# Second layer's softmax denominators: GpSimd sums four fills of probabilities, TensorE reduces the sum

## Chip, cores and metric

The kernel runs on all 8 cores of one Trainium2 chip, each core computing one of the 8 sequences (512 tokens, 128 features) with no traffic between cores. The metric is the device time in microseconds of the slowest core.

## The reference

Every core computes `x = x + block(layernorm(x))` four times: a first transformer block with windowed attention and a dense feed-forward part (with its own norms and residuals inside), a mixture of 8 experts with the best two of each token, a second windowed attention that also adds a small global attention, and a last linear mixture of 8 experts. The change is in how the second windowed attention is computed:

```
scores = einsum('bhnd,bhmd->bhnm', q, k) * scale          # 16 heads of 8 features
local_mask = (j <= i) & (abs(i - j) <= 128)
attn_local = softmax(where(local_mask, scores, -inf))
out_local  = einsum('bhnm,bhmd->bhnd', attn_local, v)
```

All products are taken from float32 data.

## The kernel before

**One order for all engines.** The text `ORDER` is a list of steps, such as `exp(1,2,3)`. Each engine (TensorE `pe`, ScalarE `act`, VectorE `dve`, GpSimd `pool`) walks the whole list and issues, in that order, the steps it has a function for (`run`). So a step's place in the list is its place in the queue of each engine that takes part, and nothing overtakes. `done(step)` gives the value that the step's semaphore has once the step is through, and all waits are written with it. There is no planner at run time. The SyncE queue only loads the weights at the start and stores four tiles at the end.

**Attention.** A layer L has 512 queries in four tiles J of 128. For each tile there are two passes. The first, `max(L,J,f)` for f = 0 to 5, forms score blocks on TensorE (L524, L532, L536) in banks 0 and 1, and VectorE takes their maxima (L976). `max_high` and `max_split` (L983, L988, VectorE) turn a tile's maxima into a pair of float16 values, and `max_rows` (TensorE L546, ScalarE L763) puts these into the rows of the queries, so that the second pass subtracts them in the matmul. The second pass is cut into fills: three for tile 0, five for tiles 1 to 3. For each fill `exp(L,J,i)` forms transposed scores on TensorE (L564, L569) in bank 2 or 3, and ScalarE writes their exponentials into the tile `probs`, a ring of three buffers of 128x512 float32 (L827). Then `pv(L,J,i)` (L588) multiplies each fill twice: with the values (`v_blocks`) and with a matrix of ones and zeros (`own_sum`), four 32-column blocks side by side. The first product accumulates the output of tile J in columns 0 to 127 of bank 4 or 5, the second its softmax denominators in columns 128 to 255. A full fill has 512 columns in each of the two halves. `recip` (L993) and `divide` (L998) on VectorE finish the attention of a tile. ScalarE may write a fill only when `pv` of the fill three before is done.

**After attention, per tile.** `out` (L605, L607) projects, `residual`, `tile_stats`, `tile_aggr` (VectorE L1006, L1010, L1015) give the moments, `rstd_tile` (GpSimd L1207, L1208) the inverse deviation, `norm_tile` (L922) and `turn_tile` (L612) the normed and turned tile, `features_tile` (ScalarE) its copies, and `last_low` (GpSimd L1284) the low half of its float16 pair. `logits`, `best`, `below`, `which`, `chosen`, `gate_exp`, `gate_sum`, `gate_recip`, `gate_mix`, `gates` form the gates on TensorE, VectorE and ScalarE (L1060 to L1093). `expert(j,half)` (L724, L730) forms four experts of a tile, `gated` (VectorE L1164 to L1170), `weighed` (ScalarE L869) and `joined` (GpSimd L1293) weigh and add them.

**Mixture of the first layer.** For each half H of the tokens and each expert e: `moe_up` (L668), `moe_tanh` (L851), `moe_gate` (L1102), `hidden_high` (ScalarE L763), `hidden_low` (GpSimd L1253), `moe_down` (L684), `moe_scale` (L1113). GpSimd also splits weights into float16 pairs (`split_m1`, `split_m2`, `split_we`: L1236 to L1238; `bias_pair`: L1265 to L1268), forms the base of the first residual (`base`, L1223), the key blocks of the fourth head group (`blocks_pool`, L1229) and the residual with the output bias (`x2`, L1279). Outputs of `moe_down` alternate between two banks, so `moe_down(1,2)` waits for `moe_scale(1,0)`.

## Time and profile before

| | us |
|---|---|
| median of 3 runs | 153.7 |
| lowest and highest | 152.07, 154.5 |
| the profiled execution | 152.12 |
| its span on the slowest core (core 4) | 150.3 |
| spans of the 8 cores | 147.1 to 150.3 |
| busy: TensorE, VectorE, ScalarE, GpSimd | 124.5, 116.9, 85.9, 82.2 |

The span runs from the first to the last instruction of a core; 1.8 us of the profiled execution lie around it. Instructions of several engines overlap, so the busy times do not add up to the span. A matmul's end is modelled, so where matmuls follow one another their starts are the better clock.

### The profile page before, as it was taken

The numbers are of one execution on the slowest core, as the hardware profiler recorded it, in microseconds if no ns is written. First come the engines' busy times: TensorE is split into PE (matmuls) and PEld (weight loads), VectorE is DVE, ScalarE is ACT, GpSimd is POOL, SyncE is SP. The second block draws the span as 40 slices with busy tenths as digits, with TensorE's granted clock in tenths as the row PEclk, the third lists the DMA queues.
The fourth block names the chain that finished last, engine by engine and source line by source line (L and its number), as shares of the span: only waits on it lengthen the run. The fifth ranks groups of instructions, "written<-read, shape, count | busy, mean of one in ns | idle before, by whom it ended". The sixth has DMA issues, their size and how long they took to land.

```text
span 150.3 us, 5882 instructions; the slowest of 8 cores (147.1 to 150.3 us)
## 1 busy us (share of the span) xinstructions
PE 124.5 (83%) x2444; PEld 89.7 (60%) x2444; DVE 116.9 (78%) x356; ACT 85.9 (57%) x195; POOL 82.2 (55%) x131
## 2 busy tenths in 40 slices
PE   4969994879998996599887749878998999999930
PEld 1343452556776884389775648554686688885510
DVE  4338989789684766998979995898889695787882
ACT  2114926788545544756676725894898747644430
POOL 2672657483999988799775835571004031312460
PEclk9999999999999999999999996999999999999996
DMA  4799970000000000000000000000000000000002
GB/s 88 194 217 294 384 235 9 7 4 4 9 4 0 4 4 0 0 4 0 0 7 0 0 0 4 0 0 4 4 4 4 4 4 4 4 0 4 0 0 72
DMA packets 2894, 5.95 MB, mean 40 GB/s; under 512 B 426, under 2 KB 1706, under 8 KB 2604
## 3 DMA queue, kind: packets, MB, share of 16 engines
q1 hardware_dynamic: 2164, 5.09, 11.9%
q10 hardware_dynamic: 704, 0.49, 1.3%
q8 instruction: 19, 0.31, 0.8%
q14 instruction: 7, 0.06, 0.1%
HBM read 5.32 MB, written 0.26 MB: 37 GB/s over the span
## 4 chain that ended last, share of the span: by engine, by line
PE 59%; DVE 12%; POOL 10%; issue 6%; DMA 5%; ACT 5%; SPq 0%; DVEq 0%; ACTq 0%
PE banks L588 11%; PE banks L564 6%; PE banks L524 5%; DMA in_front<-w_front 5%; PE banks L684 5%; PE banks L668 4%; POOL moe_hidden_pair L1253 4%; PE banks L730 3%; DVE maxima L976 3%; PE banks L472 3%; PE banks L744 2%; ACT k_blocks L802 2%; PE banks L569 2%; PE banks L607 2%; PE banks L536 2%
## 5 line engine op out<-in xcount | busy, mean ns | idle before, releaser
L976 DVE TENSOR_REDUCE maxima<-banks 128x3 f32<-128x480 f32 (+1 forms) x48 | 27.6, 590 | 2.7 <-PE banks L536 1.5
L827 ACT ACTIVATE probs<-banks 128x512 f32<-128x512 f32 (+1 forms) x36 | 19.9, 582 | 9.9 <-PE banks L588 4.8
L1253 POOL TENSOR_TENSOR moe_hidden_pair<-moe_hidden,moe_hidden_pair 128x512 f16<-128x512 f32 x16 | 18.7, 1174 | 9.6 <-ACT moe_hidden_pair L763 9.4
L524 PE MATMUL banks<-k_blocks,k_q_rows 96*32 96x480 f16 (+2 forms) x256 | 18.2, 304 | 2.0 <-DVE maxima L976 0.9
L1229 POOL TENSOR_SCALAR k_blocks<-k_q_rows,in_small 96x256 f16<-96x256 f16 x16 | 7.6, 488 | 17.6 <-ACT k_q_rows L763 17.6
L588 PE MATMUL banks<-probs,v_blocks 128*32 128x128 f32 (+3 forms) x448 | 17.1, 236 | 0.0
L684 PE MATMUL banks<-m_pair,moe_hidden_pair 128*128 128x128 f16 x192 | 13.7, 225 | 3.9 <-DVE acc L1113 2.9
L588 PE MATMUL banks<-probs,own_sum 128*32 128x64 f32 (+3 forms) x448 | 16.8, 234 | 0.0
L684 PEld LDWEIGHTS banks<-m_pair,moe_hidden_pair 128*128 128x128 f16 x192 | 12.1, 101 | 6.0 <-DVE acc L1113 3.9
L1207 POOL TENSOR_SCALAR ve<-mv 128x2 f32<-128x2 f32 (+1 forms) x16 | 3.2, 199 | 21.6 <-DVE mv L1015 16.9
L668 PE MATMUL banks<-ft_pair,m_pair 128*128 128x256 f16 x96 | 13.0, 279 | 2.0 <-DVE moe_hidden L1102 2.0
L564 PE MATMUL banks<-k_q_rows,k_blocks 104*128 104x128 f16 (+3 forms) x224 | 13.6, 199 | 1.2 <-ACT k_q_rows L763 1.2
L763 ACT ACTIVATE k_q_rows<-banks 96x512 f16<-96x512 f32 (+1 forms) x20 | 11.4, 587 | 4.5 <-PE banks L472 2.2
L564 PEld LDWEIGHTS banks<-k_q_rows,k_blocks 104*128 104x128 f16 x224 | 11.0, 98 | 4.8 <-issue 3.2
L763 ACT ACTIVATE moe_hidden_pair<-moe_hidden 128x512 f16<-128x512 f32 x16 | 10.1, 629 | 6.5 <-PE banks L684 4.9
L851 ACT ACTIVATE moe_tanh<-banks 128x512 f32<-128x512 f32 x16 | 9.4, 595 | 5.0 <-PE banks L668 4.9
L1102 DVE SCALAR_TENSOR_TENSOR moe_hidden<-moe_tanh,banks 128x512 f32<-128x512 f32 x16 | 10.9, 679 | 1.7 <-ACT moe_tanh L851 0.8
L802 ACT ACTIVATE k_blocks<-k_q_rows,in_small 96x256 f16<-96x256 f16 x28 | 11.8, 500 | 0.5 <-DVE k_q_rows L958 0.4
L588 PEld LDWEIGHTS banks<-probs,own_sum 128*32 128x32 f32 x448 | 12.0, 110 | 0.0
L588 PEld LDWEIGHTS banks<-probs,v_blocks 128*32 128x32 f32 x448 | 10.7, 110 | 1.8 <-ACT probs L827 0.2
L524 PEld LDWEIGHTS banks<-k_blocks,k_q_rows 96*32 96x32 f16 x256 | 6.9, 94 | 7.9 <-issue 3.6
L668 PEld LDWEIGHTS banks<-ft_pair,m_pair 128*128 128x128 f16 x96 | 9.3, 102 | 3.7 <-issue 1.3
(170 smaller groups left out, 308.9 us busy)
## 6 DMA issues: line engine op xcount, KB each, us to landing
in_m<-w_m SPq DMA_DIRECT2D x2, 1024.0 KB, 13.6
in_dense<-w_dense SPq DMA_DIRECT2D x1, 612.0 KB, 10.8
in_we<-w_we SPq DMA_DIRECT2D x1, 512.0 KB, 16.4
in_second<-w_second SPq DMA_DIRECT2D x1, 328.0 KB, 15.9
in_front<-w_front SPq DMA_DIRECT2D x1, 322.0 KB, 7.3
in_masks<-w_masks SPq DMA_DIRECT2D x1, 264.0 KB, 11.2
in_rope<-w_rope SPq DMA_DIRECT2D x1, 256.0 KB, 8.0
in_rope<-w_rope ACTq DMA_DIRECT2D x1, 256.0 KB, 10.3
```

Of the source, the lines that this page charges most:

```text
L524: pe.matmul(b[KB * j:KB * (j + 1), WIN * n0:WIN * (n0 + n)].rearrange("p (a b c) -> p a b c", a=n, c=KB), kq[0:PAIR, hg, 1, KB * qb:KB * ( ...
L564: pe.matmul(b[:, col:col + q], kd[0:ROWS, hg, PADB + kb].rearrange("p h k -> p (h k)"), kq[0:ROWS, hg, 1, P * J + q0:P * J + q0 + q], star ...
L588: mm = pe.matmul(b[KB * hg:KB * (hg + 1), P * half + q0:P * half + q0 + q], w, probs[:, n_fill % 3, col:col + q], start=(i == 0 and at == ...
L668: mm = pe.matmul(pair(2 + u % 2)[:, m], m1p[:, a, at:at + P], fp3[:, b, tok(H)], start=(n == 0), stop=(n == 2))
L684: mm = pe.matmul(bank(u % 2)[:, P * j:P * (j + 1)], hp[:, u % 2, a, m, P * j:P * (j + 1)], m2p[:, b, 2 * e + m], start=(m == 0 and n == 0) ...
L763: return act.activation(o, i, ACT.Copy)
L802: ins = act.activation(kd[0:PAIR, g, PADB + NBH * H:PADB + NBH * (H + 1), h, :], kq[0:PAIR, g, 0, tok(H)].rearrange("p (b k) -> p b k", k=KB),
L827: act.activation(probs[:, n_fill % 3, 0:n], bank(2 + n_fill % 2)[:, 0:n], ACT.Exp, scale=SCALE).then_inc(s_exp, 1)
L851: act.activation(mth[:, u % 2], pair(2 + u % 2), ACT.Tanh, scale=0.5 / WSCALE).then_inc(s_mth, 1)
L976: dve.tensor_reduce(mx[:, J, PB * f:PB * f + n], bank(n_fill % 2)[:, 0:WIN * n].rearrange("p (a b) -> p a b", a=n), AX.X, ALU.max).then_in ...
L1102: dve.scalar_tensor_tensor(hs[:, u % 2], mth[:, u % 2], 1.0, pair(2 + u % 2), ALU.add, ALU.mult).then_inc(s_hs, 1)
L1253: pool.tensor_tensor(hp[:, u % 2, 1], hs[:, u % 2], hp[:, u % 2, 0], ALU.subtract).then_inc(s_hlo, 1)
```

## The change

Four things change. First, for tiles 1 to 3 of the second layer, `pv` drops the product with `own_sum` for fills 0 to 3. Second, GpSimd gets nine steps `summed(1,J,i)`, i = 1 to 3: the first adds fills 0 and 1, the others add fills 2 and 3 to it, each 128x512 float32, into one of two buffers. After fill 4 (whose product with `own_sum` stays) TensorE waits for the third sum and adds four matmuls of 128 columns with it. Third, the ring of probabilities has four buffers instead of three, and ScalarE additionally waits for the sums before it overwrites a fill that they read. Fourth, the whole `ORDER` is replaced by another one, in both layers.

```diff
+SUM_LAYERS = (1,)
+RING = 4
+def in_sum(L, J, i):
+    return L in SUM_LAYERS and J > 0 and i < 4
...
-        probs = sb("probs", [P, 3, 512])
+        probs = sb("probs", [P, RING, 512])
+        summed = sb("probs_summed", [P, 2, 512])
...
-                    for half in range(2):
+                    for half in range(1 if in_sum(L, J, i) else 2):
...
+                if last and in_sum(L, J, 0):
+                    pe.wait_ge(s_sum, done("summed", L, J, 3))
+                    for hg in range(HG):
+                        mm = pe.matmul(b[KB * hg:KB * (hg + 1), P:2 * P], ones, summed[:, J % 2, P * hg:P * (hg + 1)],
+                                       start=False, stop=True, skip_group_check=True)
...
-                if n_fill >= 3:
-                    act.wait_ge(s_pv, done("pv", *FILLS[n_fill - 3]))
+                if n_fill >= RING:
+                    before = FILLS[n_fill - RING]
+                    act.wait_ge(s_pv, done("pv", *before))
+                    if in_sum(*before):
+                        act.wait_ge(s_sum, done("summed", *before[:2], max(before[2], 1)))
...
+            def summed_(L, J, i):
+                n = done("exp", L, J, i) - 1
+                pool.wait_ge(s_exp, n + 1)
+                o = summed[:, J % 2]
+                if i == 1:
+                    ring = done("exp", L, J, 0) - 1
+                    pool.wait_ge(s_exp, ring + 1)
+                    if done("summed", L, J, 1) > 6:
+                        pool.wait_ge(s_pv, max(done("pv", *f) for f in FILLS if f[1] == J - 2 and f[0] == L))
+                    ins = pool.tensor_tensor(o, probs[:, ring % RING], probs[:, n % RING], ALU.add)
+                else:
+                    pool.wait_ge(s_sum, done("summed", L, J, i - 1))
+                    ins = pool.tensor_tensor(o, o, probs[:, n % RING], ALU.add)
+                ins.then_inc(s_sum, 1)
```

The parts of the two orders that the prediction speaks of, for one engine each (steps of other engines left out):

```
TensorE, from tile 2's last fill on
before: pv(1,2,4) turn_tile(4,1) exp(1,3,1) exp(1,3,2) logits(1) expert(0,0) out(1,2) exp(1,3,3) exp(1,3,4)
        pv(1,3,0..4) turn_tile(4,2) expert(0,1) logits(2) expert(1,0) out(1,3) expert(1,1) expert(2,0)
        turn_tile(4,3) logits(3) expert(2,1) expert(3,0) expert(3,1)
after:  exp(1,3,0) exp(1,3,1) pv(1,2,4) turn_tile(4,1) exp(1,3,2) exp(1,3,3) logits(1) out(1,2) expert(0,0)
        expert(0,1) exp(1,3,4) pv(1,3,0..2) turn_tile(4,2) pv(1,3,3) pv(1,3,4) logits(2) expert(1,0) out(1,3)
        expert(1,1) expert(2,0) expert(2,1) turn_tile(4,3) logits(3) expert(3,0) expert(3,1)
GpSimd, second layer
before: blocks_pool(1,1,3) rstd_tile(4,0) x2(1) last_low(0) rstd_tile(4,1) last_low(1) rstd_tile(4,2) last_low(2)
after:  blocks_pool(1,1,3) x2(1) summed(1,1,1) summed(1,1,2) x2(0) summed(1,1,3) rstd_tile(4,0) summed(1,2,1)
        summed(1,2,2) summed(1,2,3) rstd_tile(4,1) last_low(0) summed(1,3,1) summed(1,3,2) rstd_tile(4,2)
        summed(1,3,3) last_low(1) last_low(2)
GpSimd, first mixture
before: hidden_low(1,1) rstd(3,0) hidden_low(1,2) hidden_low(1,3) x2(0) hidden_low(1,4)
after:  hidden_low(1,1) hidden_low(1,2) rstd(3,0) hidden_low(1,3) hidden_low(1,4)
VectorE, first mixture
before: moe_gate(1,2) half_stats(3,0) which(0,3) half_aggr(3,0) chosen(0,3) gate_sum(0,2) moe_gate(1,3)
        gate_sum(0,3) gate_recip(0,2) norm(3,0) gate_mix(0,2) gate_mix(0,3) gate_recip(0,3) gates(0,2) gates(0,3)
        moe_scale(1,0) moe_gate(1,4)
after:  moe_gate(1,2) half_stats(3,0) gate_mix(0,2) gate_mix(0,3) moe_gate(1,3) half_aggr(3,0) gates(0,2)
        gate_recip(0,3) moe_gate(1,4) gates(0,3) norm(3,0) moe_scale(1,0)
VectorE, first layer
before: max_split(0,0) rope_q(1) rope(1,0) rope(1,1) max(0,1,0) low_k(1) low_q(1) max(0,1,1) rows_dve(0,1,1)
after:  rope_q(1) rope(1,0) max_split(0,0) rope(1,1) low_k(1) low_q(1) max(0,1,0) max(0,1,1) max(0,1,2)
        rows_dve(0,1,1)
GpSimd, first layer
before: blocks_pool(0,0,3) base(1) bias_pair blocks_pool(0,1,3) split_m1(1)
after:  blocks_pool(0,0,3) split_m1(1) bias_pair blocks_pool(0,1,3) split_m2(1) rstd_tile(1,0) base(1)
```

## Rows read from the trace of the kernel before

**Rows 1.** Busy time by stretch, core 4: columns are named in the first line.
```profile
core 4: us, PE busy (x) PEld busy (x) DVE busy (x) ACT busy (x) POOL busy (x), PEclk, DMA share, GB/s
80.00:90.00 10.00, 6.07 (x67) 5.02 (x64) 9.71 (x32) 5.24 (x12) 6.08 (x7) 0.97 0.00 0
90.00:95.00 5.00, 5.00 (x48) 3.95 (x46) 3.15 (x9) 3.17 (x8) 2.31 (x2) 0.71 0.01 3
...
115.00:120.00 5.00, 5.00 (x82) 3.20 (x80) 4.02 (x10) 3.91 (x9) 0.00 (x0) 1.00 0.01 3
120.00:125.00 5.00, 5.00 (x186) 4.09 (x189) 4.20 (x11) 2.85 (x7) 1.70 (x4) 1.00 0.01 3
125.00:130.00 5.00, 5.00 (x175) 4.38 (x168) 2.91 (x11) 3.16 (x7) 0.96 (x3) 1.00 0.01 3
130.00:135.00 5.00, 5.00 (x150) 4.41 (x150) 4.21 (x22) 2.56 (x7) 1.17 (x3) 1.00 0.02 3
```

**Rows 2.** Spans and granted clock of two cores.
```profile
core 2: 147.2 us, clock 0.986
...
core 4: 150.3 us, clock 0.979
```

**Rows 3.** TensorE in order of time, tile 3's `pv` (first fill, next step's start).
```profile
133.34 0.43 PE L588 MATMUL banks<-probs,v_blocks 128*32 128x128 f32 x8
133.59 0.40 PE L588 MATMUL banks<-probs,own_sum 128*32 128x128 f32 x8
...
135.83 0.33 PE L612 MATMUL banks<-in_ident,nrm 128*128 128x128 f32 x1
```

**Rows 4.** GpSimd in order of time: operations near in kind or size.
```profile
25.89 2.19 POOL L1268 TENSOR_TENSOR be_pair<-in_be,be_high 2x1024 f16<-2x1024 f32 x1
...
93.04 1.16 POOL L1253 TENSOR_TENSOR moe_hidden_pair<-moe_hidden,moe_hidden_pair 128x512 f16<-128x512 f32 x1 [1.70 <-ACT moe_hidden_pair L763]
...
122.08 0.55 POOL L1208 TENSOR_TENSOR rs<-ve,minus_half 128x1 f32<-128x1 f32 x1
122.61 0.73 POOL L1279 TENSOR_TENSOR x2b<-acc,in_second 128x256 f32<-128x256 f32 x1
124.75 0.43 POOL L1284 TENSOR_TENSOR ft_pair<-ft,ft_pair 128x128 f16<-128x128 f32 x1 [1.41 <-ACT ft_pair L763]
...
137.82 0.46 POOL L1293 TENSOR_TENSOR h<-moe_tanh 128x128 f32<-128x128 f32 x1 [0.68 <-ACT moe_tanh L869]
```

**Rows 5.** ScalarE in order of time: exponentials of tile 1 and tile 3.
```profile
117.21 0.58 ACT L827 ACTIVATE probs<-banks 128x512 f32<-128x512 f32 x1
...
134.11 1.08 ACT L827 ACTIVATE probs<-banks 128x512 f32<-128x512 f32 x2 [1.97 <-PE banks L588]
```

**Rows 6.** All engines in order of time, gates of the first mixture.
```profile
84.62 2.30 POOL L1253 TENSOR_TENSOR moe_hidden_pair<-moe_hidden,moe_hidden_pair 128x512 f16<-128x512 f32 x2 [0.47 <-ACT moe_hidden_pair L763]
84.71 2.24 DVE L1086 SCALAR_TENSOR_TENSOR mix<-hit,gate_exp 128x8 f32<-128x8 f32 x2
...
86.89 0.71 POOL L1279 TENSOR_TENSOR x2b<-acc,in_second 128x256 f32<-128x256 f32 x1
86.94 0.82 DVE L1093 TENSOR_SCALAR cw<-mix,gate_sum 128x8 f32<-128x8 f32 x2
87.87 0.61 DVE L1113 SCALAR_TENSOR_TENSOR acc<-banks,cw,x 128x128 f32<-128x128 f32 x2
...
88.53 0.84 PE L684 MATMUL banks<-m_pair,moe_hidden_pair 128*128 128x128 f16 x12 [2.53 <-DVE acc L1113]
```

**Rows 7.** One line's instructions, L1086: shortest, median and longest in ns.
```profile
L1086 DVE SCALAR_TENSOR_TENSOR mix<-hit,gate_exp x8: 207/270/1187, 61.5 to 142.8; 128x8 f32<-128x8 f32 x8
```

**Rows 8.** VectorE in order of time, first layer's second half.
```profile
23.35 0.65 DVE L976 TENSOR_REDUCE maxima<-banks 128x3 f32<-128x480 f32 x1
...
23.92 0.98 DVE L946 TENSOR_TENSOR k_q_pairs<-k_q,k_q_pairs 128x256 f16<-128x256 f32 x1
...
24.83 1.25 DVE L950 TENSOR_TENSOR k_q_pairs<-k_q,k_q_pairs 128x256 f16<-128x256 f32 x1
```

More of the change, by code:

```diff
@@ L84 @@
 ORDER = """
[L85 to L87 removed]
+    clear_keys begin warm(0) half_stats(0,0) half_aggr(0,0) half_stats(0,1) rstd(0,0) warm(1) half_aggr(0,1)
+    rstd(0,1) norm(0,0) turn_half(0,0) features(0,0) base(0) norm(0,1) project(0,0) rope_k(0) warm(2) rope_q(0)
```

163 lines of the change are left out of this document (82 added, 81 removed).

## The prediction

> **What bounds the kernel now.** I read the busy time by stretch first. From 115 to 135 us, the second layer's attention, TensorE is busy 5.00 of every 5 us at the full clock, VectorE 15.3 of 20 (4.02 + 4.20 + 2.91 + 4.21), GpSimd only 3.8 [rows 1]. So in that stretch TensorE's queue sets the time, and GpSimd is nearly free. The reader should see that this does not hold elsewhere: from 80 to 90 us VectorE is busy 9.71 of 10 and TensorE 6.07 [rows 1]. Next, the cores: the slowest spans 150.3 us at a mean clock of 0.979, another 147.2 at 0.986 [rows 2], and the slowest had a granted clock of 0.71 between 90 and 95 us, after TensorE's poorly filled 80 to 90 [rows 1]. That is a part of the time at 1.2 instead of 2.4 GHz; the 3.1 us between the two cores bound what it costs. Last, the order of time around the places that the change touches.
>
> **The products that go.** Tile 3's five fills run without a break from 133.34 to 135.83 [rows 3], 2.49 us for ten halves, 0.25 each; the first half confirms it (133.59 - 133.34). In each of tiles 1 to 3 four of the halves with ones go and one, on the sum, comes: three net, nine in all, 9 x 0.25 = 2.2 us. They lie wholly on TensorE's queue, which is full there. Bounds: 2.2 if TensorE stays the limit, 0 if something else takes over, which is costed below. **Gain 2.2.**
>
> **The adds.** No 128x512 float32 add of GpSimd stands in the trace. The nearest: the same shape with float16 out takes 1.16, 128x256 float32 0.73, 128x128 float32 0.46 [rows 4]. The last two extended (0.46 + 3 x 0.27) give 1.27; four times the smallest, 1.84, is the other end. I take 1.28. Nine are 11.5 us. In one queue they stand with `x2(0)` (0.73), the powers of three `rstd_tile` (0.55 each, L1208) and one `last_low` (0.43) [rows 4]: 11.5 + 0.7 + 1.7 + 0.4 = 14.3 us. The queue can begin when tile 1's second exponential ends, 117.21 + 0.58 = 117.8 [rows 5], so its last add could end at 132.1 if it never idled. TensorE now leaves tile 3's `pv` at 135.8 and would then leave it near 133.6. The sum is thus about 1.5 us early, with nothing spare for idling: each add follows its exponential, and the `rstd_tile` and `last_low` queued behind the adds feed `turn_tile(4,2)`, which now stands in the middle of tile 3's fills, and `expert(0,0)`. For the last tile alone, the wait is at most one add and the last four matmuls after the fourth exponential (1.28 + 0.25), less the fifth exponential and its `pv` that were needed anyway (about 0.54 each, half of the pair in [rows 5], and 0.5 [rows 3]): 0.5 us; at least 0. For tiles 1 and 2 other TensorE work stands between. **Loss 0.3** (0 to 1.5, if `turn_tile(4,2)` waits for one more add).
>
> **The ports.** `gate_mix`, two VectorE instructions of 128x8 elements, took 2.24 us for the pair at 84.71, and ended together with the two GpSimd subtractions that ran from 84.62 for 2.30 [rows 6]; their usual duration is 0.27 [rows 7]. So VectorE instructions with two inputs from SBUF stand still while GpSimd reads. The Trainium skill states it as an exclusive lock (SBUF — State Buffer, section "SBUF: two separate sides"): a VectorE operation with two SBUF inputs and a GpSimd operation that reads SBUF cannot overlap, and the later one blocks fully; these rows agree. Between 117 and 133 us GpSimd goes from a fifth busy to nearly full. Eight such VectorE steps lie there: `max_split` of tiles 2 and 3, and `below`, `chosen`, `gate_mix` of two tiles. Each can lose up to 0.9 (1.12 - 0.27, half of the pair less the usual). The six of the gates feed nothing urgent; the two `max_split` release the next tile's exponentials. Taken at a third of 0.9 each, **loss 0.6** (0 to 2.5, below). The maxima themselves read PSUM and have one input.
>
> **The ring.** ScalarE's fourth buffer removes waits such as the 1.97 us before 134.11 [rows 5]. ScalarE is busy 12.5 of these 20 us [rows 1] and TensorE was full while it waited, so I cost it at nothing; without it ScalarE would wait for the adds too.
>
> **The new order.** Three places can be read.
>
> First mixture: in the old order `gate_mix` stands behind `moe_gate(1,3)` and meets two GpSimd subtractions; `gates` then meets `x2(0)` (0.82 beside 0.71), `moe_scale(1,0)` starts at 87.87, and TensorE has idled 2.53 when `moe_down(1,2)` starts at 88.53 [rows 6]. In the new order `gate_mix` comes before `moe_gate(1,3)`, `x2(0)` is moved out to the second layer, and what stands last ahead of `moe_scale(1,0)` is `norm(3,0)`, whose `rstd(3,0)` now waits behind `hidden_low(1,2)` (1.16 more, [rows 4]). So the 2.24 + 0.82 leave the end of that queue, at most 2.5 (the idle time) comes back, and the 1.16 goes against it: 2.5 - 1.2 = **gain 1.3** (0 to 2).
>
> First layer: `low_k(1)` and `low_q(1)` no longer stand behind the maximum of 23.35, 0.65 us [rows 8]; they took 0.98 and 1.25 beside `bias_pair` and may meet it still. **Gain 0.5** (-0.3 to 0.7). `base(1)` and `split_m1(1)` change places on GpSimd; `split_m1(1)` now runs in the gap before `bias_pair`, where the queue waited for its weights. I cost this at nothing; if the weights come late, it shifts `bias_pair`.
>
> Second layer's end: `expert(0,1)` and `expert(2,1)` move ahead on TensorE. The amount of work stays, and the last chain (tile 3's `recip` to `expert(3,1)`) starts when its `pv` ends. I take nothing (-0.5 to 0.5). All other moves, many dozens, I cannot price singly: -1 to 1 together, taken as nothing.
>
> **Sum**, against the profiled execution: 2.2 - 0.3 - 0.6 + 1.3 + 0.5 = 3.1 us, so 152.1 - 3.1 = 149.0. That execution was among the fastest of its kind; the median shown is 153.7, from which the same sum gives 150.6. I name the middle, **149.8**.
>
> **Rivals.**
>
> *The adds move the limit to VectorE.* If each of the eight two-input steps pays its 0.9, that is 7.2 us on VectorE. It idles 4.7 of the 20 us there [rows 1], so 2.5 come on the path instead of 0.6, and if the order brings nothing (the 1.8 above), the sum is 2.2 - 0.3 - 2.5 = -0.6. The time is 152.7, or with the median's offset up to 154.3. For it: the trace has the blocking in plain sight. Against: VectorE's share from 125 to 130 is 2.91 of 5, so the idle time is where tile 2's fills are. The same result comes from a milder form, the reordering costing what the products give. This is what full weight on the lock rule would give; by the sum above it costs 0.6.
>
> *GpSimd's queue becomes the limit, and the kernel slower.* The place is the third sum of each tile, with `rstd_tile` and `last_low` queued behind. The decisive number is the duration of one add: the queue overtakes TensorE from (1.5 / 9) + 1.28 = 1.45 us on. To be over 2% slower than now it must be late by some 6.1 us, which is (6.1 + 1.5) / 9 + 1.28 = 2.1 us per add. A two-input GpSimd operation of 2.19 is in the trace, with 1024 elements per row [rows 4]; at that price 9 x 0.91 - 1.5 = 6.7 us late, 149.8 + 6.7 = 156.5. Against: at 512 elements the trace has 1.16. VectorE's own instructions blocking the adds would have to supply the rest.
>
> *The low clock goes.* If TensorE is better filled before 90 us, the slowest core keeps 2.4 GHz there, as the core with 147.2 did [rows 2]. Of the 3.1 us between the cores about 2 would then come on top: 147.8.
>
> *The change does less than it says*: TensorE's ones products are hidden anyway because TensorE waits for ScalarE in between. Rows at 5.00 of 5 busy speak against it, though ends are modelled; this is within the first rival.
>
> **Chances.** The sum as forecast 0.48, with its own range 147.9 to 151.6; the low clock gone besides 0.10; the products' gain eaten up (first rival and its milder form) 0.29; GpSimd's queue 0.13. The range that leaves out no more than 2 in 10 reaches from 147.2 to 153.6. A change of 2%, about what a measurement of this kernel can tell, puts the bound at 150.6 from the median shown. Faster by more: two thirds of the forecast's 0.48 and all of 0.10, together 0.43. Slower by more: most of GpSimd's 0.13 and a little of the first rival, 0.14. The rest, 0.43, is within 2%. The forecast's centre lies just over the bound.
>
> **What would show it.** For the products: the `own_sum` matmuls at L588 fall by 84 (28 per tile), and 12 appear on the sums; TensorE's time from tile 1's first fill to tile 3's last falls by about 2. For the adds: their mean, 1.28, and whether TensorE's row with the sums has idle time before it that ends in a GpSimd add. For the ports: `max_split` and the gates' steps near 1 us instead of 0.2 to 0.3. For the order: `moe_scale(1,0)` starting about 1.3 earlier relative to `moe_gate(1,2)`, and the pair `gate_mix` no longer 2.24. For the clock: the slices near 90 us. The forecast is wrong if the add takes more than 1.45, if TensorE is idle by more than 1 us between 115 and 135, or if the first 60 us change by more than 1.

## The result, and the profile after

The changed kernel takes 158.17 us (median of 10, 157.94 to 161.96) against 153.88 (median of 10, 151.62 to 155.15) for the kernel before: a ratio of 1.038, with a 95% interval of 1.034 to 1.043. It is slower, and outside the forecast's range of 147.2 to 153.6. The profiled execution took 158.16. From here on a comparison leaves out an execution in which one die's cores ran over 1% longer than the other's at a lower clock, or which took over 1.5% more than the quickest of its kernel.

The head of its page: span, busy times, and the granted clock in 40 slices.

```profile
span 156.4 us, 5611 instructions; the slowest of 8 cores (151.7 to 156.4 us)
...
PE 126.9 (81%) x2300; PEld 88.8 (57%) x2300; DVE 123.8 (79%) x356; ACT 85.1 (54%) x195; POOL 92.9 (59%) x140
...
PEclk9977999569999999999999999999999999999996
```

TensorE has less to do and is busy 2.4 us longer, and two stretches, from 8 to 16 and from 27 to 35 us, ran below the full clock. Nothing of the change's main part, the sums, is at work there. The slices near 90 us, at a low clock before [rows 1], are full now.

Busy time by stretch, core 4 (columns in the first line):

```profile
core 4: us, PE busy (x) PEld busy (x) DVE busy (x) ACT busy (x) POOL busy (x), PEclk, DMA share, GB/s
...
10.00:15.00 5.00, 5.00 (x17) 3.09 (x16) 2.35 (x5) 0.75 (x2) 3.53 (x5) 0.66 0.95 257
20.00:30.00 10.00, 6.16 (x77) 3.99 (x75) 9.44 (x15) 3.11 (x9) 6.96 (x7) 0.85 0.14 56
30.00:40.00 10.00, 7.51 (x226) 4.98 (x224) 7.46 (x14) 6.17 (x15) 4.28 (x7) 0.80 0.01 4
...
90.00:95.00 5.00, 4.29 (x46) 3.06 (x43) 4.83 (x17) 3.60 (x7) 3.87 (x5) 1.00 0.00 0
...
130.00:135.00 5.00, 4.95 (x128) 4.14 (x126) 3.58 (x14) 3.37 (x11) 4.51 (x6) 1.00 0.01 3
```

The *offset* of a step is its end in one kernel less its end in another. Core 4 before against core 4 after: `rope_q(0)` +1.9, `max_split(0,0)` +5.4, `max_split(0,1)` +7.2, `moe_scale(1,0)` +6.5, `moe_scale(1,7)` +4.5, `recip(1,2)` +4.1, `recip(1,3)` +5.5, the last `gated` +5.6. So 7 us are lost before 40 us, 2.7 come back by the end of the first mixture, and 1.4 more go between tile 2 and tile 3 of the second layer. Core 4 of the kernel before is a late reference, as it lost clock itself near 90 us: it ends 3.1 after its own core 6, which lost none, and 1.7 of these lie between `moe_scale(1,0)` and `moe_scale(1,7)`. Against core 6 of before, core 4 of the changed kernel ends 8.7 late, and only 1.1 comes back between `max_split(0,1)` and `moe_scale(1,7)`.

**The start.** VectorE and TensorE before, core 4:

```profile
5.62 0.60 DVE L922 TENSOR_SCALAR nrm<-xin,mv,rs 128x128 f32<-128x128 f32 x2 [1.21 <-POOL rs L1208]
8.34 0.29 DVE L910 BATCH_NORM_STATS2 st<-xin 128x6 f32<-128x128 f32 x1 [2.12 <-DMA xin<-x_dram]
...
9.29 0.67 PE L451 MATMUL banks<-features,in_front 128*128 128x256 f32 x2 [1.45 <-ACT features L771]
9.80 0.59 PE L452 MATMUL banks<-features,in_front 128*128 128x256 f32 x2
```

and after:

```profile
7.14 0.29 DVE L929 BATCH_NORM_STATS2 st<-xin 128x6 f32<-128x128 f32 x1 [2.30 <-DMA xin<-x_dram]
...
7.83 0.57 DVE L941 TENSOR_SCALAR nrm<-xin,mv,rs 128x128 f32<-128x128 f32 x2
...
8.55 0.41 PE L451 MATMUL banks<-in_ident,nrm 128*128 128x128 f32 x2 [1.40 <-DVE nrm L941]
9.70 0.89 PE L461 MATMUL banks<-features,in_front 128*128 128x256 f32 x2 [0.75 <-ACT features L787]
10.39 1.06 PE L462 MATMUL banks<-features,in_front 128*128 128x256 f32 x2
11.24 1.06 PE L463 MATMUL banks<-features,in_front 128*128 128x256 f32 x2
12.10 1.06 PE L464 MATMUL banks<-features,in_front 128*128 128x256 f32 x2
```

`norm(0,0)` used to run first and the statistics of the second half came behind it. In the new order the statistics, which wait for a transfer until 7.14, stand ahead of the norm. It starts 2.2 us later, TensorE stands idle in two pieces (1.40 and 0.75), and its projection then falls to the lower level: 0.85 from 10.39 to 11.24 and 0.86 on to 12.10, instead of 0.43. Over the eight cores `norm(0,0)` starts at 6.16 to 9.05 us, where before it was 5.09 to 5.93.

**At 25 us.** VectorE, GpSimd and TensorE after, core 4:

```profile
25.02 2.11 POOL L1287 TENSOR_TENSOR be_pair<-in_be,be_high 2x1024 f16<-2x1024 f32 x1
25.07 2.35 DVE L961 TENSOR_TENSOR k_q<-rope_t 128x256 f32<-128x256 f32 x1
...
27.34 0.16 DVE L1007 SCALAR_TENSOR_TENSOR maxima_pairs<-maxima,maxima_pairs 128x16 f16<-128x16 f32 x1
...
27.55 0.27 PE L556 MATMUL banks<-in_identh,maxima_pairs 128*8 128x128 f16 x1 [3.48 <-DVE maxima_pairs L1007]
```

`rope(1,0)`, one instruction with two inputs from SBUF, began 0.05 us after `bias_pair`'s subtraction and took 2.35 us instead of 0.4. `max_split(0,0)` stands behind it now, and TensorE waits 3.48 us for that. The Trainium skill (SBUF — State Buffer, section "SBUF: two separate sides") calls this an exclusive lock that is held for the whole instruction; these rows agree, with a price of 1.9 us for one VectorE instruction.

The two places are linked. What each core of this execution shows (granted clock: the lowest of its 5 us stretches):

| core | clock, 10 to 20 us | `rope(1,0)`, us | TensorE idle before `max_rows(0,0)`, and its start | clock, 25 to 45 us | span |
|---|---|---|---|---|---|
| 0 | 0.77 | 1.01 | 3.71, 27.08 | 0.59 | 155.3 |
| 1 | 0.50 | 2.35 | 3.48, 30.01 | 0.66 | 155.9 |
| 2 | 1.00 | 0.42 | 1.20, 22.36 | 0.66 | 151.7 |
| 3 | 0.66 | 1.70 | 2.49, 27.98 | 1.00 | 153.0 |
| 4 | 0.66 | 2.35 | 3.48, 27.55 | 0.61 | 156.4 |
| 5 | 1.00 | 0.41 | 1.20, 22.73 | 0.50 | 154.4 |
| 6 | 1.00 | 0.41 | 1.20, 22.60 | 0.53 | 154.4 |
| 7 | 0.50 | 1.63 | 2.42, 29.27 | 0.67 | 155.3 |

The five cores whose clock fell at the start are the five whose `rope(1,0)` met `bias_pair`: the subtraction starts at 24.7 to 27.5 us, and `rope(1,0)` moves from before it (21.8 to 22.2 on cores 2, 5 and 6) to beside it. Yet these three too lost clock at 25 us, and on cores 5 and 6 `low_q(1)`, which comes later, took 2.34 beside the subtraction. I call such a stretch at 1.2 GHz a *spell*. The clock lost in one (the shortfall from 1.00, summed over its stretches) is 1.7 us for core 4's first (10 to 15 us at 0.66) and 3.5 for its second (20 to 30 at 0.85, 30 to 40 at 0.80). What a spell costs differs with the place: in the kernel before, near 90 us, 1.7 between `moe_scale(1,0)` and `moe_scale(1,7)` on each of the four cores that had one.

**The first mixture**, VectorE after:

```profile
91.02 0.57 DVE L1105 SCALAR_TENSOR_TENSOR mix<-hit,gate_exp 128x8 f32<-128x8 f32 x2
...
94.41 0.60 DVE L1132 SCALAR_TENSOR_TENSOR acc<-banks,cw,x 128x128 f32<-128x128 f32 x2
```

and TensorE at `moe_down(1,2)`:

```profile
95.07 0.84 PE L700 MATMUL banks<-m_pair,moe_hidden_pair 128*128 128x128 f16 x12
```

The pair `gate_mix` takes 0.57, not 2.24 [rows 6]. The idle 2.53 before `moe_down(1,2)` is gone.

**The sums.** All of them, core 4, by line (shortest, median, longest in ns; first and last start):

```profile
L1318 POOL TENSOR_TENSOR probs_summed<-probs_summed,probs x6: 1260/1266/1278, 123.1 to 138.7; 128x512 f32<-128x512 f32 x6
L1315 POOL TENSOR_TENSOR probs_summed<-probs x3: 1270/1272/1281, 121.7 to 134.2; 128x512 f32<-128x512 f32 x3
```

GpSimd, VectorE and TensorE in order of time around the last one:

```profile
138.69 1.27 POOL L1318 TENSOR_TENSOR probs_summed<-probs_summed,probs 128x512 f32<-128x512 f32 x1
138.75 1.28 DVE L941 TENSOR_SCALAR nrm<-x,mv,rs 128x128 f32<-128x128 f32 x1
...
140.09 0.33 PE L628 MATMUL banks<-in_ident,nrm 128*128 128x128 f32 x1 [1.08 <-DVE nrm L941]
...
141.04 0.40 PE L605 MATMUL banks<-probs_summed,own_sum 128*32 128x128 f32 x8
```

The last product with a sum has no idle time before it: no sum was late. But the sum at 138.69 held up `norm_tile(4,2)`, which began 0.06 later and took 1.28 instead of its usual 0.34, and `turn_tile(4,2)`, which stands inside tile 3's fills, waited 1.08 for it.

### The profile page after: what moved, and what is told of

Same layout as the page of the kernel before. It is cut to its first block, busy times and chain, and to the rows that moved or that the text cites. A ratio compares the mean times of both kernels' runs of the same rounds, so it can differ in the third digit from the quotient of the medians.

```text
span 156.4 us, 5611 instructions; the slowest of 8 cores (151.7 to 156.4 us)
## 1 busy us (share of the span) xinstructions
PE 126.9 (81%) x2300; PEld 88.8 (57%) x2300; DVE 123.8 (79%) x356; ACT 85.1 (54%) x195; POOL 92.9 (59%) x140
## 3 DMA queue, kind: packets, MB, share of 16 engines
q1 hardware_dynamic: 2164, 5.09, 11.4%
## 4 chain that ended last, share of the span: by engine, by line
PE 48%; DVE 19%; POOL 10%; issue 9%; ACT 6%; DMA 4%; ACTq 1%; POOLq 0%; DVEq 0%
PE banks L599 7%; PE banks L534 6%; PE banks L574 5%; DMA xin<-x_dram 4%; DVE nrm L941 4%; PE banks L700 4%; DVE maxima L995 3%; POOL rs L1227 3%; PE banks L482 2%; PE banks L684 2%; PE banks L760 2%; ACT k_blocks L818 2%; PE banks L646 2%; PE banks L579 2%; POOL moe_hidden_pair L1272 1%
## 5 line engine op out<-in xcount | busy, mean ns | idle before, releaser
L995 DVE TENSOR_REDUCE maxima<-banks 128x3 f32<-128x480 f32 (+1 forms) x48 | 27.1, 591 | 4.5 <-PE banks L546 3.4
L534 PE MATMUL banks<-k_blocks,k_q_rows 96*32 96x480 f16 (+2 forms) x256 | 19.9, 320 | 3.0 <-issue 1.3
L599 PE MATMUL banks<-probs,v_blocks 128*32 128x128 f32 (+3 forms) x448 | 15.8, 239 | 0.0
L574 PE MATMUL banks<-k_q_rows,k_blocks 104*128 104x128 f16 (+3 forms) x224 | 14.2, 202 | 0.6 <-ACT k_q_rows L779 0.4
L700 PEld LDWEIGHTS banks<-m_pair,moe_hidden_pair 128*128 128x128 f16 x192 | 11.5, 98 | 3.7 <-DVE acc L1132 2.1
L599 PE MATMUL banks<-probs,own_sum 128*32 128x128 f32 (+3 forms) x280 | 11.6, 242 | 0.0
L546 PE MATMUL banks<-in_masks 128*32 128x192 bf16 (+1 forms) x144 | 11.3, 252 | 0.0
L684 PEld LDWEIGHTS banks<-ft_pair,m_pair 128*128 128x128 f16 x96 | 8.6, 98 | 4.1 <-issue 1.5
```

What stands on the lines that cost most here:

```text
L534: pe.matmul(b[KB * j:KB * (j + 1), WIN * n0:WIN * (n0 + n)].rearrange("p (a b c) -> p a b c", a=n, c=KB), kq[0:PAIR, hg, 1, KB * qb:KB * ( ...
L546: mm = pe.matmul(o[:, :, 0:5:4, :], identb[:, own], mask_q[:, 0:n, :, :], start=False, stop=True, skip_group_check=True)
L574: pe.matmul(b[:, col:col + q], kd[0:ROWS, hg, PADB + kb].rearrange("p h k -> p (h k)"), kq[0:ROWS, hg, 1, P * J + q0:P * J + q0 + q], star ...
L599: mm = pe.matmul(b[KB * hg:KB * (hg + 1), P * half + q0:P * half + q0 + q], w, probs[:, n_fill % RING, col:col + q], start=(i == 0 and at ...
L684: mm = pe.matmul(pair(2 + u % 2)[:, m], m1p[:, a, at:at + P], fp3[:, b, tok(H)], start=(n == 0), stop=(n == 2))
L700: mm = pe.matmul(bank(u % 2)[:, P * j:P * (j + 1)], hp[:, u % 2, a, m, P * j:P * (j + 1)], m2p[:, b, 2 * e + m], start=(m == 0 and n == 0) ...
```

## The experiments

Where an expectation speaks of theory A, it is the order; its rival is the sums. The time of a run is the median of n executions out of m, then the kernel before in the same session in the same way, then the range of all m. Where n is 1 for the kernel before, the ratio is a hint, and the argument rests on cores and steps. Offsets are against core 6 of the kernel before, which had no spell, unless another core is named. Where the order is edited, the diff shows the steps that move.

### Which part: the order or the sums

**order_only**: the new order and the four buffers, but no sums.

```diff
-SUM_LAYERS = (1,)
+SUM_LAYERS = ()
```

> The changed kernel's order and its ring of four, but without the nine sums: all products with ones stay on TensorE. Theory A (the new order makes the kernel slow, by VectorE instructions that meet GpSimd's and by a later start): the marks of the first layer lie 4 to 7 us later than before as in the changed kernel, and the time is 156 to 160. Theory B (the sums make it slow, through GpSimd's queue and the shared port): 152 to 155, within 1% of before.

160.07 (4 of 4) against 150.51 (1 of 7); all 159.08 to 160.92 against 150.51 to 156.84. The kernel is as slow without its sums, so the order, with the ring of four, is enough to make it slow, as theory A had it. Cores 1 and 6, which had no spell, spanned 148.5 and 148.9; core 2, with three, 159.1. This run also holds the clearest pair of rows on the clock. TensorE on core 1:

```profile
22.12 0.22 PE L555 MATMUL banks<-in_identh,maxima_pairs 128*8 128x128 f16 x1 [1.20 <-DVE maxima_pairs L1006]
...
23.61 0.38 PE L573 MATMUL banks<-k_q_rows,k_blocks 104*128 104x128 f16 x4 [0.52 <-ACT k_q_rows L778]
...
23.89 0.33 PE L573 MATMUL banks<-k_q_rows,k_blocks 104*128 104x96 f16 x4
```

and on core 3 of the same execution:

```profile
22.21 0.22 PE L555 MATMUL banks<-in_identh,maxima_pairs 128*8 128x128 f16 x1 [1.20 <-DVE maxima_pairs L1006]
...
23.70 0.38 PE L573 MATMUL banks<-k_q_rows,k_blocks 104*128 104x128 f16 x4 [0.52 <-ACT k_q_rows L778]
...
23.98 0.53 PE L573 MATMUL banks<-k_q_rows,k_blocks 104*128 104x96 f16 x4
```

The same idle times (1.20, 0.52), 0.09 us apart. Then the same matmuls take 0.53 on core 3 and 0.33 on core 1. Core 3 spans 152.9.

**sums_old_order**: the changed kernel with the old order, each sum right behind its exponential.

```diff
-exp(1,2,1) ... exp(1,2,2)
+exp(1,2,1) summed(1,2,1) ... exp(1,2,2) summed(1,2,2)
```

> The order before, with each sum put right behind the exponential that it needs, and the ring of four. Theory A (order): the sums alone take 2.2 us from TensorE and give back up to 1.5 where they block VectorE, so ratio to before 0.985 to 1.00. Theory B (sums): the ratio is 1.02 to 1.04 as in the changed kernel.

156.69 (2 of 4) against 150.51 (1 of 7); all 155.95 to 158.07. Theory A expected a gain and missed. Core 5 against core 5 before: the offset grows from +0.70 at the second layer's start to +1.22 at `recip(1,1)`, +1.65 at `recip(1,2)`, +3.04 at `recip(1,3)` and +3.19 at the end, so tile 3 alone takes 1.4. On each of the eight cores the growth is 2.49 to 2.55. The sums alone, in the old order, cost 2.5 us instead of giving 2.2. Here a sum is late, too; TensorE, core 5:

```profile
135.62 0.43 PE L605 MATMUL banks<-probs_summed,own_sum 128*32 128x128 f32 x8 [0.62 <-POOL probs_summed L1318]
```

**old_to_second**: the old order up to `moe_scale(1,7)`, the new one behind it, with the sums.

> The order before up to the last step of the first mixture, the changed kernel's order and its sums from there on. Theory A with the loss in the first layer: the changed trace is 4.5 us late at the first maximum of the second layer and 5.6 at the end, so some 1 us slower than before here, ratio 1.00 to 1.01. If the second layer's new order and sums carry the loss: 1.03 or more.

152.87 (1 of 4) against 150.51 (1 of 7); all 152.87 to 157.04. Cores without a spell: 148.8 to 149.2. On core 6 the second layer's offset goes from -0.17 to +1.17: the new second layer costs 1.3 (1.1 to 1.4 over the eight cores). Up to `moe_scale(1,7)` its three cores without a spell keep within 0.2 of the kernel before, with the ring of four in place: so the ring alone changes nothing in the first layer. In the second layer it was not tried apart from the order.

**second_order_only**: the same, without the sums.

```diff
-SUM_LAYERS = (1,)
+SUM_LAYERS = ()
```

> The order before up to the last step of the first mixture, the changed order from there on, without the sums: what the second layer's order does alone. Beside old_to_second, whose cores without a spell span 148.8 to 149.2 against 147.2 before: if the sums carry these 1.7 us, the cores without a spell span 147.0 to 147.5 here; if the order does, 148.5 to 149.5.

155.96 (4 of 5) against 154.12 (3 of 7): a ratio of 1.013, interval 0.997 to 1.030, so not told from 1. No core was without a spell, so the spans of such cores that the expectation asks for can't be read. On core 4 the second layer's offset goes from +2.18 to +4.13 (1.7 to 2.0 over the eight cores). Over the old order without sums, the order of the second layer thus costs about 1.95; with the sums it costs 1.34. The difference, 0.6, is what nine sums bring net in the new order; between order_only, core 1 (2.24) and the changed kernel, core 6 (1.35), it is 0.9. The other way round the same total reads differently: the sums put into the old order cost 2.5, and the new order gives 1.2 of that back. So neither share belongs to the order or the sums alone.

**two_tiles**: old_to_second with sums in tiles 1 and 2 alone.

```diff
-    return L in SUM_LAYERS and J > 0 and i < 4
+    return L in SUM_LAYERS and J in (1, 2) and i < 4
```

> As old_to_second, but with sums for tiles 1 and 2 alone; tile 3 keeps its products with ones. If the last tile's sum (which held norm_tile(4,2) for 1.28 instead of 0.35 us, and TensorE behind it) is what the sums cost, the cores without a spell span 147.0 to 147.8. If the sums cost the same in each tile, 148.2 to 148.7.

154.2 (1 of 4) against 154.12 (3 of 7); all 153.47 to 166.72. No core was without a spell here either. On core 4 the second layer costs 0.87 (0.8 to 0.9 over the eight cores): the sums of tiles 1 and 2 give about 1.1, and tile 3's take 0.5 back. These are differences between cores of different executions; I hold them good to some 0.3.

### The start and 25 us

**old_start**: the changed kernel with the old order up to `rope_q(0)`.

```diff
-half_stats(0,1) rstd(0,0) warm(1) half_aggr(0,1) rstd(0,1) norm(0,0) turn_half(0,0)
+rstd(0,0) warm(1) base(0) norm(0,0) half_stats(0,1) turn_half(0,0) half_aggr(0,1)
```

> The changed kernel with the order before in the first 12 us alone (up to rope_q(0)), so that norm(0,0) is ahead of the statistics of the second half, which wait for their load. Theory A1 (a late first norm costs 0.4 us and a stretch at the low clock 1.5 more, all on the path): the rotations come 1.9 us earlier, ratio to before 1.025 instead of 1.038. Rival (the start is caught up by later waits, since the collision with GpSimd near 25 us ends with the weights' landing and not with the start): ratio 1.035 to 1.04.

156.42 (3 of 4) against 150.51 (1 of 7); all 155.99 to 162.89 against 150.51 to 156.84. On one execution of before, the ratio of 1.025 that was expected and its rival's 1.035 can't be told apart. No core had a spell at 10 to 20 us, and all eight met `max_rows(0,0)` with 1.20 us of idle time: its meeting with `bias_pair` is gone, so the start had caused it. But cores 0, 2, 4 and 5 still had a spell from 25 us on (spans 151.5 to 154.2), and the slowest sets the time. The four others span 147.3 to 148.2, as the undisturbed cores of the kernel before do (147.1 to 147.3). **So at full clock, and with the old start, the change gains nothing.** Core 6 before against core 6 here: `max_split(1,0)` -1.45, `recip(1,0)` -1.91, `recip(1,2)` -1.56, `recip(1,3)` -0.11, the end -0.03. The gain of the order is there until tile 2, and is lost in tile 3. TensorE there, old_start, core 6:

```profile
128.12 0.38 PE L741 MATMUL banks<-be_pair,two_rows 128*128 128x512 f16 x1
...
129.35 0.88 PE L600 MATMUL banks<-probs,v_blocks 128*32 128x128 f32 x40
131.32 0.33 PE L629 MATMUL banks<-in_ident,nrm 128*128 128x128 f32 x1 [1.08 <-DVE nrm L942]
131.58 0.65 PE L600 MATMUL banks<-probs,v_blocks 128*32 128x32 f32 x24
...
132.60 0.39 PE L667 MATMUL banks<-in_second,one_row 128*128 128x8 f32 x2
```

and before, core 6:

```profile
130.22 0.42 PE L588 MATMUL banks<-probs,v_blocks 128*32 128x128 f32 x8
...
132.71 0.33 PE L612 MATMUL banks<-in_ident,nrm 128*128 128x128 f32 x1
```

The sum works out: -1.56 at tile 2, `expert(0,1)` moved in front of tile 3's `pv` +0.86 (128.12 to 128.98), `turn_tile(4,2)` moved inside it +0.26 (131.32 to 131.58), its wait +1.08, three products fewer -0.75. Together -0.11, which is the offset measured.

Two more prices come from the changed kernel's core 6, which had no spell at the start and one at 25 us, against core 6 here. The late norm alone made `rope_q(0)` 1.07 late and `rope_k(1)` 0.51. The spell then took the offset from 0.51 at `max_split(0,0)` to 6.60 at `max_split(0,1)`: 6.1 us, where its shortfall of clock is 3.4 (25 to 30 us at 0.53, 30 to 35 at 0.79). What makes up the rest was not taken apart.

**bias_late**: the changed kernel with `bias_pair` behind `norm(3,1)`, at the start of the second layer.

```diff
-pv(0,0,0) bias_pair rows_act(0,1,2)
+pv(0,0,0) rows_act(0,1,2)
...
+norm(3,1) bias_pair
+                pool.wait_ge(s_norm, done("norm", 3, 1))
```

> The changed kernel with bias_pair moved on GpSimd from about 23 us to after the norm of the second layer's second half (about 106 us), where GpSimd is idle. Theory P (the rotation sum of 2.35 us waits for bias_pair through the shared port): rope(1,0) takes 0.4, max_rows(0,0) comes about 1.9 us earlier, the low clock near 25 to 35 us is rarer, ratio 1.01 to 1.02. If the rotation only meets another GpSimd instruction instead (split_m1 shifted), the ratio stays above 1.03.

156.84 (1 of 5) against 151.92 (1 of 7); all 156.84 to 165.81 against 151.92 to 156.96. Theory P was right on the wait and wrong on the time. `rope(1,0)` takes 0.41 or 0.42 on all cores and `max_rows(0,0)` waits 1.20, even on the four that had lost clock at the start. But now the subtraction meets the second layer's `max_split(1,0)`, core 4:

```profile
102.84 2.11 POOL L1289 TENSOR_TENSOR be_pair<-in_be,be_high 2x1024 f16<-2x1024 f32 x1
102.94 2.04 DVE L1008 SCALAR_TENSOR_TENSOR maxima_pairs<-maxima,maxima_pairs 128x16 f16<-128x16 f32 x1
```

and cores 0, 2, 4 and 5 have a spell near 110 us that no core had before. The wait and the spell were moved, not removed.

**start_and_bias**: both edits.

> The changed kernel with both: the order before in the first 12 us and bias_pair late. Theory C with P: neither low clock in the first 40 us, spans 147 to 149 on all cores as on those of old_start that kept the clock, ratio 0.97 to 0.985. If more than the two places carries the loss: 1.00 or more.

154.95 (4 of 6) against 151.92 (1 of 7); all 154.06 to 160.47. Three cores had no spell (148.9 to 149.3, where 147 to 149 on all cores was expected); the others had theirs between 20 and 40 us or near 105. Core 4: -1.60 at `moe_scale(1,7)`; then `max_split(1,0)` takes 2.04 again, and the end is at +1.22.

**before_bias_late**: the kernel before, with `bias_pair` late.

> The kernel before with bias_pair moved as in bias_late. low_k and low_q took 0.98 and 1.25 us beside bias_pair and should take 0.42 each, so 1.4 us less to the spread of the second half; theory P: ratio 0.985 to 0.995. If the place is covered by other waits: 1.00. The spell of low clock near 90 us should stay, as nothing there is changed.

153.46 (2 of 5) against 151.92 (1 of 7); all 153.37 to 162.83. The expected gain did not come. Here too the first layer gains (core 1, which had no spell: -1.63 at `moe_scale(1,7)`) and `max_split(1,0)` at 2.04 gives nearly all of it back (-0.24 at the end), with new spells near 105 us on three cores. Moving the split pays only if it meets nothing at its new place.

### Is it the idle time? Filling it

Fillers are matmuls of a tile of zeros into a bank that holds nothing at that time.

**warm_filled**: the changed kernel with six fillers ahead of `turn_half(0,0)` and fourteen ahead of `max_rows(0,0)`.

```diff
-WARM = (10, 2, 12, 2)
+WARM = (10, 8, 12, 2, 14)
-max_rows(0,0)
+warm(4) max_rows(0,0)
```

> The changed kernel, with 6 more filler matmuls of zeros (128x512, about 0.22 us each) in front of turn_half(0,0) and 14 in front of max_rows(0,0), where TensorE stood idle for 1.4 and 3.5 us; nothing else moves, and the waits stay. Theory C (half or more of the loss is the low clock after these idle stretches): no granted clock under 1 between 10 and 40 us on most cores, spans 149 to 152, ratio to before 0.99 to 1.01. Theory A (the waits themselves are the loss, the clock is only a sign of them): spans stay 153 to 156, ratio 1.03.

154.59 (2 of 4) against 151.92 (1 of 7); all 153.62 to 161.54 against 151.92 to 156.96. TensorE, core 4:

```profile
22.52 3.19 PE L761 MATMUL banks<-zeros 128*128 128x512 f16 x14
25.63 0.22 PE L557 MATMUL banks<-in_identh,maxima_pairs 128*8 128x128 f16 x1
```

Seven of the eight cores had no spell at all up to 140 us. Against core 4 of the changed kernel: `rope_q(0)` -1.2, `max_split(0,0)` -2.8, and from `max_split(0,1)` to the end -5.6. Against core 6 before that core had lost 8.7, so filling two idle places gives back 5.6 of 8.7: the clock that follows them, and the meetings that the delay brings, are the larger part of the loss. They are not the whole. The seven cores without a spell span 149.2 to 151.6, against 147.1 to 147.3 before; core 4 is still 1.7 late at `rope_q(0)` and 3.1 at the end, and the time is not below that of before. One core (154.6) still had a spell.

**start_filled**: the six fillers at the start alone.

```diff
-WARM = (10, 2, 12, 2)
+WARM = (10, 8, 12, 2)
```

> The changed kernel with the 6 filler matmuls ahead of turn_half(0,0) alone. Of the 5.6 us that warm_filled gave one core, this should give the part of the start: no granted clock under 1 between 10 and 20 us, rope_q(0) about 1.2 us earlier, the spell near 25 to 35 us still there on most cores; ratio 1.02 to 1.035. If the start's low clock brings the second spell with it, ratio under 1.02.

157.57 (1 of 6) against 154.27 (1 of 7); all 157.57 to 164.65 against 154.27 to 158.28. I read the first 40 us and core 2. No core had a spell at 10 to 20 us. Core 2, without any spell, against core 3 of the changed kernel (one spell, at the start): `rope_q(0)` -1.6, `rope_k(1)` -2.6, the end -2.9. That is what the spell at the start costs that core, with the meeting at 25 us that it brings; the late norm is in both runs. Seven cores had a spell at 25 to 35 us, though six of the eight now met `max_rows(0,0)` with 1.20 us of idle time: the second place loses clock by itself.

**before_filled**: eleven fillers in the kernel before, ahead of `moe_down(1,2)`, where TensorE idled 2.53 [rows 6].

```diff
-WARM = (10, 2, 12, 2)
+WARM = (10, 2, 12, 2, 11)
-moe_down(1,2)
+warm(4) moe_down(1,2)
```

> The kernel before with 11 filler matmuls of zeros (about 2.4 us) into a free bank ahead of moe_down(1,2), where TensorE stood idle for 2.53 us on every core and half of the cores then ran 3.4 us at the low clock. Theory C (an idle stretch of about 2.5 us makes a low-clock spell a matter of chance for each core, and the slowest of eight cores almost always has one): no spell near 90 us, spans 147.2 to 147.6 on all cores, time about 149, ratio 0.965 to 0.985. Rival (the spell costs nothing, since VectorE leads there): ratio 1.00.

151.90 (3 of 4) against 154.12 (3 of 7): 0.986, interval 0.970 to 1.002, so a gain is likely and not shown by the time alone. No core has a spell near 90 us, where four had one in the kernel before (spans 148.3 to 150.3 against 147.1 to 147.3). But four cores of this execution (0, 1, 2 and 6) have one at 25 to 31 us, and the slowest, core 6, spans 152.1, so the spans of 147.2 to 147.6 on all cores that were expected did not come. The four cores of before that had no spell had idled just as long. TensorE of the kernel before, core 6:

```profile
87.05 0.84 PE L684 MATMUL banks<-m_pair,moe_hidden_pair 128*128 128x128 f16 x12 [2.53 <-DVE acc L1113]
```

and the stretch behind it on the same core (columns as above):

```profile
90.00:95.00 5.00, 4.15 (x56) 2.90 (x53) 4.29 (x12) 4.40 (x10) 3.47 (x3) 1.00 0.01 3
```

Same idle time, clock 1.00 here and 0.71 on core 4 [rows 1].

Whether the idle time matters is a question of counts, as one core shows nothing. Over the profiled executions of all 18 kernels here, the cores whose granted clock fell to the lower level at each place:

| place | kernels | cores |
|---|---|---|
| 8 to 12 us | the new start, nothing added (3) | 12 of 24 |
| | the old start, or the new one with six fillers (15) | 1 of 120 |
| 23 to 32 us | the new first layer, with either start and either place of `bias_pair` (7) | 35 of 56 |
| | the same with fourteen fillers ahead of `max_rows(0,0)` (1) | 1 of 8 |
| | the old first layer (10) | 11 of 80 |
| 84 to 92 us | the old first mixture, 2.52 or 2.53 us idle before `moe_down(1,2)` on every core (6) | 39 of 48 |
| | the same, eleven fillers (4) | 0 of 32 |
| | the new first mixture (8) | 3 of 64 |

So the spells go when the idle time is filled, all but one, and at the third place with nothing else changed in before_filled. The change took away one place at risk, at 1.7 us a spell, and raised the risk at two, where a spell cost 2.9 (start_filled, core 2 against core 3) and 6.1 (old_start, core 6).

### What is left, and a better version

**changed_mended**: the changed kernel with the old start and `bias_pair` behind `max_split(1,0)`.

```diff
+                pool.wait_ge(s_mhl, done("max_split", 1, 0))
```

> The changed kernel with the order before in the first 12 us and bias_pair on GpSimd after max_split(1,0), where it can hold nothing up (in start_and_bias it held max_split(1,0) for 2.04 us). If the late first norm, the rotation sum beside bias_pair and the low clock after both are all that makes the change slow: spans of cores without a low-clock spell 147.0 to 147.6 instead of 148.9 to 149.3, time 149.5 to 152.5, ratio 0.97 to 0.99. If not: 1.00 or more.

153.88 (3 of 6) against 154.27 (1 of 7); all 153.29 to 158.82 against 154.27 to 158.28. The cores without a spell spanned 148.9 to 149.3 where 147.0 to 147.6 was expected: a miss. Core 6: `max_split(1,0)` -1.08, `max_split(1,1)` -0.60, `recip(1,2)` -0.38, `recip(1,3)` +1.06, the end +1.14. The two places are not the whole loss; tile 3 of the second layer takes 1.4 here as well. And the new place of `bias_pair` is not free: in old_start core 6 went from -1.45 at `max_split(1,0)` to -2.10 at `max_split(1,1)`. GpSimd and VectorE here, core 6:

```profile
103.41 2.13 POOL L1289 TENSOR_TENSOR be_pair<-in_be,be_high 2x1024 f16<-2x1024 f32 x1
104.30 1.33 DVE L1142 TENSOR_TENSOR gkd<-k,in_small 128x64 f32<-128x64 f32 x1
```

The product for the global attention takes 1.33 instead of the 0.21 of old_start.

**splits_late**: before_filled, with `bias_pair` and `split_we(0)` behind `max_split(1,0)` and `split_we(1)` behind `blocks_pool(1,1,3)`.

> As before_filled, and bias_pair (after max_split(1,0)) and the two split_we moved on GpSimd into the second layer's idle stretch. Theory P: 1.6 us earlier in the first layer as measured in before_bias_late, without the 2.04 us wait that it put on max_split(1,0); GpSimd's queue at 57 to 66 us loses two times 2.3 us, which the chain of waits had there: 1 to 4 us more. Ratio 0.94 to 0.97. Rival (TensorE and VectorE lead there): as before_filled less 1.6, ratio 0.96 to 0.975.

149.91 (4 of 4) against 154.12 (3 of 7): 0.977, interval 0.964 to 0.990; faster, though less than expected. No core has a spell near 25 or 90 us; two have one near 107. Core 6, the slowest: -1.15 at `max_split(1,0)`, but +0.24 at `max_split(1,1)` and +0.79 at the end (cores 1 to 5: 0.0 to +0.25). Between the two, the global product (1.18 beside `bias_pair`) and `blocks_dve(1,1,0)` (1.76 instead of 0.86, beside `split_we(0)`) are held up.

**spread_out**: the same with `split_we(0)` behind `hidden_low(1,3)` and `split_we(1)`, `x2(0)` behind `blocks_pool(1,1,3)`.

```diff
-bias_pair (behind pv(0,0,0)), split_we(0) (behind norm_tile(1,2)), split_we(1) (behind chosen(0,1)), x2(0)
+hidden_low(1,3) split_we(0) ... rstd(3,1) bias_pair ... blocks_pool(1,1,3) split_we(1) x2(0)
```

> The kernel before with the fillers ahead of moe_down(1,2), bias_pair after max_split(1,0), split_we(0) in GpSimd's idle 2.6 us after hidden_low(1,3), split_we(1) and x2(0) after blocks_pool(1,1,3). splits_late was 1.15 us ahead at max_split(1,0) and 0.8 behind at the end, as split_we held max_split(1,1) up by 1.4; without that 145.0 to 146.5 on cores without a spell, ratio 0.955 to 0.975. If split_we only moves the collision: as splits_late, 0.975.

149.3 (3 of 4) against 154.27 (1 of 7): 0.968, without an interval. All four executions, 148.71 to 151.35, lie below all seven of before, 154.27 to 158.28, and below the ten of before in the first comparison, 151.62 to 155.15. It beats both kernels: the changed one stood at 1.038 of before. Its slowest and its quickest core:

```profile
core 2: 147.5 us, clock 0.988
core 3: 145.7 us, clock 0.986
```

and TensorE at the filled place, core 2:

```profile
83.94 2.54 PE L744 MATMUL banks<-zeros 128*128 128x512 f16 x11
86.99 0.84 PE L684 MATMUL banks<-m_pair,moe_hidden_pair 128*128 128x128 f16 x12 [0.51 <-DVE acc L1113]
```

All cores lie between 145.7 and 147.5 and none has a spell, so the slowest is hardly slower than the rest. It has no sums, and the old order but for the steps in the diffs.

**spread_filled**: spread_out with four more fillers at the start and four ahead of `exp(0,0,0)`.

```diff
-WARM = (10, 2, 12, 2, 11)
+WARM = (10, 6, 12, 2, 11, 4)
```

> As spread_out, with 4 more fillers at the start and 4 ahead of exp(0,0,0) (TensorE idle 1.23 us there). Theory C: the spells near 12 and 25 us that some cores of before_filled had become rarer, so the same spans with less spread, ratio 0.95 to 0.97; the fillers themselves cost 0 to 0.5 us.

150.66 (3 of 5) against the 149.3 of spread_out; all 150.46 to 156.05. The eight cores' mean span is 147.4 instead of 146.5. Where no clock was being lost, these fillers bring nothing, and cost about 1 us of their own.

## Why the prediction was wrong

**What was wrong first: the step "all other moves, many dozens, I cannot price singly: -1 to 1 together, taken as nothing".** The start is one of those moves and was not read. `norm(0,0)` went behind a step that waits for a transfer. On a core that keeps its clock this makes `rope_q(0)` 1.07 late (core 6, changed kernel against old_start). Twelve of 24 cores did not keep it, and on one of them the spell, with the meeting at 25 us that it brought, is worth 2.9 us (start_filled). Two rows of before would have shown it: the norm at 5.62, the statistics at 8.34 behind 2.12 us of waiting.

**Second: the first layer, "gain 0.5 (-0.3 to 0.7)".** The prediction used the rule of two inputs for the gates and for the second layer, and not where the order now puts `max_split(0,0)` behind `rope(1,0)`, on the path of TensorE, at the time of `bias_pair`'s 2.19 us [rows 4]. On core 4 the gain it named did come: `low_k(1)` and `low_q(1)` take 0.42 each, not 0.98 and 1.25. It came because `rope(1,0)` took the blow in their place: 2.35, and 3.48 us of idle TensorE. On cores 5 and 6, where `rope(1,0)` was early enough, it did not come: they take 1.25 and 2.34. `split_m1`, costed at nothing, is not the culprit on core 4: the subtraction starts at 25.02, before at 25.89 [rows 4].

**Third: the clock was weighed as a gain alone.** "The low clock goes" at 90 us was right: no core of the changed kernel has a spell there. But new idle places in the first 35 us are new chances of one, and cores 2, 5 and 6 lost clock there with 1.20 us of idle time at the most. The prediction's own test, wrong "if the first 60 us change by more than 1", is the one that failed: `max_split(0,1)` moved by 7.2 us on core 4.

**Terms by size.**
- *One add, 1.28*: measured 1.27. The rival of GpSimd's queue (over 2.1 an add) was rightly put low, and no sum was waited for on core 4; in the old order one was, by 0.62 (sums_old_order). The time it named, 156.5, is near the result by luck, as another mechanism made it.
- *The products, gain 2.2, less 0.3 and 0.6, net 1.3*: in the new order the runs give 0.6 net (0.9 from another pair of runs), 1.1 in tiles 1 and 2 and -0.5 in tile 3; in the old order -2.5. The wait that was bounded at "0 to 1.5, if `turn_tile(4,2)` waits for one more add" did occur, 1.08, but through the port: `norm_tile(4,2)` reads one tile from SBUF and was not among the eight steps counted.
- *The ports*: `gate_mix(1,0)` 1.15, `max_split(1,2)` 0.69, `below(1,0)` 0.58; the other five of the eight steps 0.15 to 0.22. Right in kind, and 1.9 us of VectorE's time instead of the 7.2 at full price.
- *The second layer's end, 0*: wrong. The order of the second layer, without sums, costs about 1.95. Of this `expert(0,1)` ahead of `pv(1,3,0)` is 0.86, against the prediction's own sentence that the last chain starts when tile 3's `pv` ends. What stands ahead of that start is not free because the total work stays. The rest of the 1.95, in tiles 1 and 2, was not taken apart.
- *The first mixture, gain 1.3, and the first layer, 0.5*: about right at full clock, 1.0 and 0.4 (old_start, core 6: -0.39 at `max_split(0,1)`, -1.43 at `moe_scale(1,7)`).

At full clock and with the old start the sum should have been -1.4 by `moe_scale(1,7)`, +1.4 in the second layer, 0 in all. The 4.3 us by which the median rose are then the start, the meeting at 25 us and the clock, all of which the sum had at nothing or at a gain. They share it differently from core to core: core 6 had the late norm (1.07 at `rope_q(0)`) and the spell at 25 us (6.1), core 4 all three; warm_filled, which fills the idle time of these two places, gave 5.6 of core 4's 8.7 us back.

**Not settled.** Why one core loses clock behind an idle place and another does not, with the same rows up to then, is not shown: I can say which places are at risk and not on which core. Nor is it shown why a spell at 25 us costs more than its shortfall of clock. The moves in tiles 1 and 2 were not tried singly, nor the ring of four apart from the order in the second layer.
